# Gated attention: three PSUM banks for the first-pass scores, one for the gate product

## The diff under test

The first bank of PSUM moves on by one: the first-pass scores get banks 0 to 2 in place of 0 and 1, the second-pass scores keep two banks (3 and 4), and the gate product has bank 5 alone in place of 4 and 5. The waits follow from the lengths of these ranges. `score(c)` waits until the exponential of chunk c-3 has been taken, before c-2. `weights(c)` waits until weigh(c-1) is done, before weigh(c-2). The wait of weigh on the keys' exponential has the same value as before.

```diff
@@ -2014,8 +2014,8 @@
-    SCORE_A, SCORE_B, GATE, O_BANK = range(0, 2), range(2, 4), range(4, 6), 6
-    NA = len(SCORE_A)
+    SCORE_A, SCORE_B, GATE, O_BANK = range(0, 3), range(3, 5), range(5, 6), 6
+    NA, NB = len(SCORE_A), len(SCORE_B)
     EB = 4
@@ -2260,7 +2260,7 @@
                 act.sem_inc(s_exped, NA)
-                act.sem_inc(s_keys_exped, 2)
+                act.sem_inc(s_keys_exped, NB)
@@ -2318,7 +2318,7 @@
-                    dve.wait_ge(s_keys_exped, n_b + 3)
+                    dve.wait_ge(s_keys_exped, n_b + NB + 1)
                     dve.wait_ge(s_gate, n_b + 1)
```

## The program it belongs to

```python
x = x + L0(_gn(x)); x = x + L1(_gn(x)); x = x + L2(_gn(x)); x = x + L3(_gn(x))
...
def _L1_conv_ref(x, W_qkv, gp_w, t_param, W_proj):
    ...
    attn = jax.nn.softmax(jnp.einsum('bhnd,bhmd->bhnm', q, k) * scale, axis=-1)
    gw = jax.nn.softmax(jnp.einsum('bhnd,hmd->bhnm', q, gp) / t, axis=-1)
    group_weight = jnp.einsum('bhnm,bhkm->bhnk', gw, gw)
    attn = attn * group_weight
    attn = attn / (attn.sum(axis=2, keepdims=True) + 1e-08)
    out = jnp.einsum('bhnm,bhmd->bhnd', attn, v)
    ...
    return out @ W_proj
```

## The kernel as it stood

| | |
|---|---|
| time, median of 3 runs | 10442.65 us (10437.97 to 10445.35) |
| profiled execution, its own time | 10437.45 us |
| profiled execution, span | 10435.6 us |
| PE busy over the span | 8031.3 us (77%) |
| DVE busy over the span | 7004.7 us (67%) |
| ACT busy over the span | 4772.2 us (46%) |
| 3600 to 6000 us, inside the gated attention: PE busy | 551.30, 552.60, 549.36, 552.58 us of each 600 us |
| the same stretch: DVE busy | 499.05, 504.75, 499.96, 504.89 us of each 600 us |
| the same stretch: ACT busy | 501.08, 502.56, 501.24, 503.59 us of each 600 us |
| the same stretch: granted TensorE clock | 0.98, 0.99, 0.98, 0.99 of full speed |

### Its profile

How to read it: one execution, slowest core, us unless ns; L and a number is a source line. 1 busy time by engine, 2 the same in 40 slices (tenths; PEclk the granted TensorE clock), 3 DMA queues, 4 the chain that set the end, 5 groups by cost and what they waited for, 6 DMA issues and landing times. The chain is left out here.

```text
span 10435.6 us, 164950 instructions
## 1 busy us (share of the span) xinstructions
PE 8031.3 (77%) x43764; PEld 3788.2 (36%) x43764; DVE 7004.7 (67%) x15202; ACT 4772.2 (46%) x10416; POOL 1694.1 (16%) x1484
## 2 busy tenths in 40 slices
PE   5856776776674799999999999833653999999995
PEld 2423332333442233333333333322443444444442
DVE  4768888886344688888888888668421666666652
ACT  0273333333222788888888888510265222222220
POOL 0006666664131000000000000021243000000000
PEclk9969999998885799999999999967855999999996
DMA  3145555554263011111111100131623443433325
GB/s 153 76 169 166 169 168 167 159 166 138 101 232 99 1 28 28 28 28 28 28 28 28 28 21 22 61 132 66 238 57 75 85 79 79 79 78 79 78 48 167
DMA packets 426363, 953.54 MB, mean 91 GB/s; under 512 B 140797, under 2 KB 269237, under 8 KB 393848
## 3 DMA queue, kind: packets, MB, share of 16 engines
q1 hardware_dynamic: 420632, 939.87, 31.2%
q10 hardware_dynamic: 5184, 7.08, 0.2%
HBM read 694.01 MB, written 252.72 MB: 91 GB/s over the span
## 5 line engine op out<-in xcount | busy, mean ns | idle before, releaser
L2347 DVE TENSOR_REDUCE at_nmax<-at_ps 128x384 f32 (+1 forms) x2592 | 1440.7, 556 | 494.0 <-PE at_ps L2177 478.8
L2278 ACT ACTIVATE at_junk<-at_ps,at_nmax 128x384 bf16<-128x384 f32 x2592 | 1511.6, 583 | 496.8 <-DVE at_nmax L2347 465.5
L2323 DVE SCALAR_TENSOR_TENSOR at_w<-at_ps,at_e 128x384 f32<-128x384 f32 x2592 | 1421.5, 549 | 35.5 <-PE at_ps L2177 29.7
L2275 ACT ACTIVATE at_e<-at_ps 128x384 f32<-128x384 f32 x2592 | 1255.6, 485 | 130.5 <-PE at_ps L2177 128.0
L2693 ACT ACTIVATE at_w<-at_ps 128x768 f32<-128x768 f32 x648 | 526.1, 812 | 1601.3 <-PE at_ps L2630 1601.3
L827 PE MATMUL ss_ps<-ss_read,ss_idn 128*128 128x512 f32 (+1 forms) x2304 | 921.4, 524 | 369.9 <-POOL ss_read L793 369.9
L793 POOL TENSOR_TENSOR ss_read<-ss_state,ss_cb 128x768 f32<-128x768 f32 x576 | 1042.5, 1810 | 281.8 <-DVE ss_state L922 187.8
L2730 DVE TENSOR_REDUCE at_nmax<-at_ps 128x1 f32<-128x384 f32 x1296 | 682.6, 555 | 582.7 <-PE at_ps L2608 523.8
L2177 PE MATMUL at_ps<-at_ka,at_qa 96*128 96x384 bf16 x2592 | 890.4, 344 | 228.8 <-ACT at_junk L2278 145.6
L866 ACT ACTIVATE ss_ps<-ss_dt,ss_a_rate 128x768 f32<-128x768 f32 x576 | 521.8, 906 | 1168.0 <-DVE ss_state L922 1156.7
L2177 PE MATMUL at_ps<-at_qa,at_ka 99*128 99x384 bf16 x2592 | 864.5, 334 | 83.1 <-ACT at_e L2275 58.4
(11 more groups left out here) (218 smaller groups left out, 13162.8 us busy)
## 6 DMA issues: line engine op xcount, KB each, us to landing
ss_cb<-c_rows SPq DMA_DIRECT2D x1152, 192.0 KB, 3.4
split<-ps_p SPq DMA_DIRECT2D x72, 576.0 KB, 6.1
gn_x<-x SPq DMA_DIRECT2D x12, 2304.0 KB, 19.2
plain<-ps_y SPq DMA_DIRECT2D x24, 1152.0 KB, 4.2
at_rel<-rel_h SPq DMA_DIRECT2D x108, 216.0 KB
xn<-gn_x SPq DMA_DIRECT2D x9, 2304.0 KB, 9.6
at_xs<-split SPq DMA_DIRECT2D x36, 576.0 KB
at_xs<-split SPq DMA_DIRECT2D x36, 432.0 KB
```

The source lines that it names most:

```text
L2275: act.activation(e[:, (NC * k + c) % EB, :], bank(SCORE_B, c), ACT.Exp).then_inc(s_keys_exped, 1)
L2278: act.activation(junk[:, c % NA, :], bank(SCORE_A, c), ACT.Exp, bias=nmax[:, ta + k, c:c + 1], accum_out=zsum[:, ta + k, c:c + 1]).then_in ...
L2323: dve.scalar_tensor_tensor(w[:, k, c * SW:(c + 1) * SW], bank(GATE, c), 1.0, e[:, (NC * k + c) % EB, :], ALU.mult, ALU.mult, accum_out=dpa ...
L2347: dve.tensor_reduce(nmax[:, ta + k, c:c + 1], bank(SCORE_A, c), AX.X, ALU.max, negate=True).then_inc(s_max_taken, 1)
```

## On the chip

New time over old: 1.032, so slower.

The changed kernel takes 10,774.8 us (10,768.5 to 10,785.1) where the kernel before takes 10,441.4 us: a ratio of 1.032, 95% interval 1.0302 to 1.0338. It is slower, by 333 us. The forecast was 10,775 us in a range of 10,640 to 10,880 us.

The account below looks back on a forecast made before the run. The prediction held that in the gated attention three engines take turns and none is full. About 0.2 + 0.1 + 0.1 + 0.4 = 0.8 us a tile over 432 tiles added 345 us: 10,775 us, range 10,640 to 10,880.

Parts of the forecast that it names:

- The gate product is released only as the next maximum starts, and the next score stands behind it: Chunks without values: gate product waits for weigh until 0.08 us after the maximum starts; step 1.33 us, before 1.0 to 1.1.
- Then the loop settles near 1.15 us a chunk: Later chunks: once VectorE waits, weigh ends earlier against the next maximum, and the loop gate, weigh, gate settles near 1.15 us.
- The first values chunk grows by 0.4 us to 1.9 us; the second and the one behind it stay: Values chunks: the late gate product pushes values; first step about 1.9 us instead of 1.5, second and next chunk unchanged.
- 432 tiles of one price; the head borders take little off: Whole attention: about 0.8 us for each of 24 x 18 = 432 tiles, 345 us; uneven head borders take little off.
- The third bank stays unused: First-pass scores: TensorE cannot run ahead because the gate product waits before the next score, so the third bank stays unused.
- The end of the layer, priced like the rest: Last tiles: no price of their own, counted among the 432 tiles at about 0.8 us each.
- The TensorE clock should stay: TensorE: its clock was expected not to change; no time was put on it.
- The way to the other side: Rival: gate's wait hidden, scores ready for values chunks, 432 x 1.0 us off, about 10,010 us; faster by over 0.2%: 0.05.
- both values stalls: Values chunks: VectorE's two waits for scores, 0.5 us each, because TensorE is late; the rival has both go.

## Afterwards

### Why the prediction was right in size, and which of its steps were off

The layer works through 24 heads of 18 tiles, each tile in six chunks, zero to five. For a chunk TensorE makes the scores twice, for the first pass and for the second ("keys"), and the gate product; VectorE takes the maximum of the first-pass scores and later multiplies the exponentials of the second pass by the gate product ("weigh"). In chunks four and five (the values chunks) TensorE also multiplies by the values.

The main cause: with one PSUM bank for the gate product, TensorE can't make that product until VectorE has done the weigh that reads the one before it, and the next score and the values stand behind it in TensorE's queue. With that bank alone taken away the kernel took 10,824.6 us, more than the whole change's 10,774.8 us (10,441.4 us before), and in the stretch where both passes run it was 3416.5 us long, like the changed kernel's 3411.5 us, against 3085.5 us before. The third score bank didn't cause the loss; it took 52 us off, in another place.

The forecast was 345 us for the tiles and 10,775 us in all. Point by point:

- **The gate product is released only as the next maximum starts, and the next score stands behind it.** Held. Behind the maximum of chunk one the gate product started after 0.21 us (0.2 us estimated) and the score after 0.71 us (0.70 us), and the maximum after that came 0.63 us later (0.63 us). The median step is 1.34 us where it was 1.13 us (1.33 us forecast). The signal from VectorE to TensorE, put at 0.1 us, took 0.13 us there and 0.06 us in the loop shown below.
- **Then the loop settles near 1.15 us a chunk.** Failed. The next two steps are 1.01 and 1.27 us: nothing and 0.18 us more than before, where 0.1 us each was forecast. VectorE waited 0.20 us before the maximum of chunk two and so finished its weigh earlier against it; the gate product behind it then started 0.14 us ahead of the maximum. The three steps together grew by 0.39 us, where 0.4 us was forecast.
- **The first values chunk grows by 0.4 us to 1.9 us; the second and the one behind it stay.** The way was right, the size a little off: 0.30 us, to 1.82 us, and the other two steps stayed at 1.54 and 0.95 us. The gate product started 0.05 us ahead of the maximum there, not behind it; before the change it had started 0.33 us ahead (4508.93 against 4509.26). The growth of a tile is 0.69 us where 0.8 us was forecast.
- **432 tiles of one price; the head borders take little off.** Wrong; the total hit by luck, as misses cancelled. 408 tiles run both passes, and 408 x 0.69 = 281 us of the 326 us that this stretch lost. The head borders added the other 45 us: in the nine tiles in the middle of a head the mean growth is 0.69 us, in a head's first tile 1.72 us (7.14 to 8.86 us), in its sixth 1.36 us (9.76 to 11.12 us). That makes 22 x 1.03 = 23 us and 22 x 0.67 = 15 us more.
- **The third bank stays unused.** Wrong for the first part, 24 tiles that make scores alone: 170.0 us became 118.1 us. Where both passes run it held for the change as made (the same steps with two and three score banks). With three score banks and still two for the gate product this stretch gained too, 126.5 us against a kernel with two and two, so the bank is useful in itself.
- **The end of the layer, priced like the rest.** The last 24 tiles have the second pass alone. They need a gate product for each weigh and have no first-pass work beside it, and the missing bank costs most here: 126.1 us became 179.2 us, 2.2 us a tile and not 0.8 us. That 53 us happens to pay back the 52 us gained in the first part.
- **The TensorE clock should stay.** It fell. Where both passes run the granted clock is 0.97 after 0.98, and (1 - granted clock) x length grew from 47 us to 92 us; in a head's first tile the granted clock fell from 0.95 to 0.81 in the mean. In the last part it is 0.91 after 0.99. What this cost in time was not taken apart from the waits.
- **The way to the other side.** The rival in which the gate product's wait stays hidden and both values stalls go, for about 10,010 us, did not come: VectorE's wait for scores in the layer rose from 479 to 633 us.

The loop that one bank makes is seen bare in the last part of the changed kernel (timeline; gate product, weigh, the read of its accumulator, and the next gate product):

```profile
6945.64 0.34 PE L2177 MATMUL at_ps<-at_gi,at_gj 120*128 120x384 bf16 x1 [0.40 <-DVE at_w L2323]
...
6946.09 0.56 DVE L2323 SCALAR_TENSOR_TENSOR at_w<-at_ps,at_e 128x384 f32<-128x384 f32 x1 [0.50 <-PE at_ps L2177]
...
6946.57 0.08 DVE L2323 DVE_READ_ACCUMULATOR at_w<-at_ps,at_e 128x1 f32 x1
...
6946.71 0.34 PE L2177 MATMUL at_ps<-at_gi,at_gj 120*128 120x384 bf16 x1 [0.40 <-DVE at_w L2323]
```

From gate product to gate product it takes 1.07 us: 0.45 us until weigh starts, 0.56 us until its accumulator has been read (6946.57 + 0.08 = 6946.65), and 0.06 us for the signal back. VectorE stands idle for 0.50 us of it. Over this last part the median distance from weigh to weigh is 1.07 us, and 0.71 us in the kernel before, where a second bank lets the gate product be made during the weigh before (in its trace one starts at 6651.78, inside the weigh from 6651.65).

Neither of two other orders of TensorE's queue removed this wait; they moved it. With values put ahead of the gate product the kernel took 10,706.0 us, 69 us less than the change: the scores came earlier, and weigh waited instead, 361 us against 87 us. With the gate product issued one chunk later it took 10,878.2 us: the maxima waited only 72.8 us for scores, and weigh waited 690.4 us for gate products. Its median tile is that of the change (7.95 against 7.93 us); the time above it was lost at the head borders, with the granted clock at 0.95 where both passes run.

The Trainium skill, page "Perfetto Trace Analysis", section "Matmuls", says that independent matmul groups should rotate through different PSUM banks, so that reading one overlaps the making of the next. By that rule one bank for the gate product loses time, and the trace agrees: 1.07 us a chunk in the bare loop with VectorE idle for 0.50 us of it.

### What to carry to other kernels

Before a buffer is moved from one product to another, ask of each what its maker waits for: the number of banks sets how far ahead an engine may run, and going from two to one takes away all of it, while from two to three adds only what other waits leave. A wait that is added in the middle of an in-order queue is charged to everything behind it, so count it at each step of a repeating pattern (a step with slack hides it, the next one doesn't), and price the first and last stretches apart, where one pass runs alone.

Here a third bank for the first-pass scores gained 175 us (10,412.4 to 10,237.3 us) when it came from the outputs' banks, in a kernel that leaves out a ninth of the output columns, and the kernel lost 333 us when it came from the gate product's.

### What the runs showed of the hardware

The first part of the layer, 24 tiles that make scores alone, ran at the granted clock of 0.50 (1.2 GHz) from start to end in every kernel, for 118 us as for 170 us, though TensorE's matmuls fill 103 of the 118 us by the profile. A weight load there waits for ScalarE again and again, 0.51 or 0.75 us at a time. The timeline of the changed kernel in that part:

```profile
3380.33 0.10 PEld L2177 LDWEIGHTS at_ps<-at_ka,at_qa 96*128 96x128 bf16 x1 [0.51 <-ACT at_junk L2278]
3380.34 0.50 PE L2177 MATMUL at_ps<-at_ka,at_qa 96*128 96x384 bf16 x1
```

Where both passes run the clock fell at head borders, before the change too. In the changed kernel TensorE waited 2.78 us for a weigh, and the matmuls behind that wait ran at half clock for some 6 us, with steps of 1.60 us between maxima (4501.42, 4503.02 and 4504.62) in place of 1.0 to 1.3 us:

```profile
4499.60 0.50 PE L2177 MATMUL at_ps<-at_gi,at_gj 120*128 120x384 bf16 x1 [2.78 <-DVE at_w L2323]
...
4501.42 0.56 DVE L2347 TENSOR_REDUCE at_nmax<-at_ps 128x1 f32<-128x384 f32 x1 [0.64 <-PE at_ps L2177]
...
4505.93 0.34 PE L2177 MATMUL at_ps<-at_qa,at_ka 99*128 99x384 bf16 x1
```

In the kernel before, TensorE waited 2.25 us at the same place (a head's third tile, 4445.60 us in its trace), and that tile's granted clock was 0.79; here it is 0.65.

The Trainium skill, page "TensorE: Matmul & The Clock Gate", Part 1, says that the clock follows how busy TensorE has been of late, between 1.2 and 2.4 GHz. The fall behind a wait agrees with it; the first part shows that a high busy share of matmuls in the profile doesn't mean the full clock.
